# Attention scores from four row tiles into four banks, and a new order of steps

## The diff under test

The keys are stored without padding, [128, 4, 256] for each part: row group r of chunk c is head 4c + r. The scores of four heads are now matmuls of 32 rows on four row tiles, into four banks. ONE scores its 16 heads in one session, TWO 8 heads in each of two; a session waits until the maxima of the one before are read. The step "scores" is now PE's alone and "max" is VectorE's; "o_add" is split off "o_proj". The mask is turned once per tile, and the copies of the early maxima and sums ("keep") go away. The query parts are written whole (ONE) or in halves (TWO), instead of three chunks and one. The x turn of ONE waits until all maxima of the tile before it are taken; the router and rank results go to m_ps instead of a score bank. ScalarE's zero fill of the padding is gone.

```diff
-ONE, TWO, WIDE = Width(1, 4, 1, 2), Width(2, 2, 1, 3), Width(KTILES, 1, 4, 0)
+    def session(self, group):
+        return group * self.hpg * self.sessions // H
+    def score_at(self, h):
+        return h // 4 % max(1, DC // self.sessions) * self.keys
+ONE, TWO, WIDE = Width(1, 4, 1, 1, DC), Width(2, 2, 1, 2, DC // 2), Width(KTILES, 1, 4, H, DC)
...
-    ONE: """new scores 2, next x_turn, new p_turn 1, new pv 0, new keep, old o_turn,
-            new scores 3, old o_proj, new exp 2, new p_turn 2, new pv 1, new exp 3, old h_norm,
-            next q_proj, next q_rest, next mask_rest, new p_turn 3, old h_turn, new pv 2, next scores 0, next exp 0,
-            old router, next scores 1, new sums, new pv 3, next exp 1, new o_norm, next p_turn 0, old rank""",
-    TWO: """new scores 3, new p_turn 1, new exp 2, new scores 4, new pv 0, old o_turn,
-            new p_turn 2, new pv 1, new keep, old o_proj, new exp 3,
-            new scores 5, new p_turn 3, next x_turn, new pv 2, new exp 4,
-            new scores 6, new p_turn 4, next q_proj, new pv 3, new exp 5, old h_norm,
-            new scores 7, new p_turn 5, next q_rest, next mask_rest, new pv 4, new exp 6,
-            next scores 0, new p_turn 6, old h_turn, new pv 5, new exp 7,
-            next scores 1, new p_turn 7, old router, new pv 6, next exp 0,
-            next scores 2, next p_turn 0, new sums, new pv 7, next exp 1, new o_norm, old rank""",
+    ONE: """new p_turn 0, new exp 2, old o_turn, new max 3, new p_turn 1, new exp 3, new pv 0, old o_proj, old o_add,
+            new p_turn 2, new pv 1, new p_turn 3, next x_turn, old h_norm, next q_proj, next mask, new sums,
+            old h_turn, new pv 2, old router, next scores 0, next max 0, next exp 0, new pv 3,
+            next max 1, next exp 1, new o_norm, next max 2, old rank""",
+    TWO: """new p_turn 0, old o_turn, new exp 2, new max 3, new p_turn 1, new pv 0, new exp 3,
+            new p_turn 2, new pv 1, new p_turn 3, new scores 1, new max 4, new exp 4, new pv 2,
+            new max 5, new exp 5, new pv 3, old o_proj, new max 6, new exp 6, new max 7, new exp 7,
+            new p_turn 4, old o_add, next x_turn, new p_turn 5, new pv 4, old h_norm, next q_proj, next q_rest, next mask,
+            new p_turn 6, new pv 5, new p_turn 7, old h_turn, new sums, next scores 0, next max 0, next exp 0, new pv 6,
+            next max 1, next exp 1, old router, new pv 7, new o_norm, next max 2, old rank""",
...
-                            for i, j in PRODUCTS:
-                                ins = nc.tensor.matmul(bank[n % width.banks].rearrange("p (h k) -> p h k", h=width.hpg),
-                                                       q_part[i][:, h0 // 4 * P:(h0 // 4 + 1) * P],
-                                                       k_heads[j][:, h0:h0 + width.hpg, 0:width.keys],
-                                                       start=(i, j) == PRODUCTS[0], stop=(i, j) == PRODUCTS[-1])
+                            blocks = DC // width.sessions
+                            pe.wait_ge(q_ok, 4 * t + (n + 1) * blocks)
+                            for c in range(n * blocks, (n + 1) * blocks):
+                                at = width.score_at(4 * c)
+                                for i, j in PRODUCTS:
+                                    for row in range(4):
+                                        r = slice(row * DH, (row + 1) * DH)
+                                        ins = nc.tensor.matmul(bank[row][:, at:at + width.keys], q_part[i][r, c * P:(c + 1) * P],
+                                                               k_part[j][r, c, 0:width.keys],
+                                                               start=(i, j) == PRODUCTS[0], stop=(i, j) == PRODUCTS[-1])
...
-                for r, block in blocks(BIG):
-                    ins = nc.vector.tensor_copy(block, k_c[r])
-                ins.then_inc(k_big, counts)
+                big_k, small_k = (part[:, :, n * P:(n + 1) * P] for part in k_part)
+                nc.vector.tensor_copy(big_k, k_c).then_inc(k_big, counts)
                 dve.wait_ge(k_big, m + counts)
-                for (r, block), (_, of_big) in zip(blocks(SMALL), blocks(BIG)):
-                    ins = nc.vector.tensor_tensor(block, k_c[r], of_big.bitcast(F32), ALU.subtract)
-                return ins
+                return nc.vector.tensor_tensor(small_k, k_c, big_k.bitcast(F32), ALU.subtract)
```

More of the change, by code:

```diff
@@ L44 @@
 WIDE_KV = KTILES * P * DC
-KPAD = H * 2 * P
-KPAD_AT = WIDE_KV
-WT_AT = KPAD_AT + 2 * KPAD
+KEYS = DC * 2 * P
+KEYS_AT = WIDE_KV
+WT_AT = 2 * WIDE_KV
 BASE = 1
@@ L72, with __init__ @@
 class Width:
-    def __init__(self, ktiles, heads_per_group, chunks_per_group, ahead):
+    def __init__(self, ktiles, heads_per_group, chunks_per_group, sessions, q_cut):
         self.ktiles = ktiles
@@ L82, in __init__ @@
         self.chunks = self.groups * chunks_per_group
-        self.ahead = ahead
-        self.banks = ahead + ahead % 2
+        self.sessions = sessions
+        self.q_cut = q_cut
         self.slots = 4 if chunks_per_group == 1 else 1
-        self.scored = SCORED // self.groups
+        self.scored = SCORED // sessions
         self.turned = TURNED // self.chunks
@@ L120 @@
     WIDE: "new x_turn, new q_proj, "
-          + ", ".join(f"new scores {g}, new exp {g}, " + ", ".join(f"new p_turn {WIDE.cpg * g + c}, new pv {WIDE.cpg * g + c}" for c in range(WIDE.cpg))
+          + ", ".join(f"new scores {g}, new max {g}, new exp {g}, " + ", ".join(f"new p_turn {WIDE.cpg * g + c}, new pv {WIDE.cpg * g + c}" for c in range(WIDE.cpg))
                       for g in range(WIDE.groups))
-          + ", new sums, new o_norm, new o_turn, new o_proj, new h_norm, new h_turn, new router, new rank",
+          + ", new sums, new o_norm, new o_turn, new o_proj, new o_add, new h_norm, new h_turn, new router, new rank",
@@ L124 @@
 }
-ENTRY = """next x_turn, old o_turn, next q_proj, next q_rest, old o_proj, next mask_rest,
+ENTRY = """next x_turn, old o_turn, next q_proj, next q_rest, old o_proj, old o_add, next mask,
            old h_norm, next kv 0, old h_turn, old router, next kv 1, old rank,
-           next scores 0, next exp 0, next scores 1, next exp 1, next p_turn 0, next scores 2"""
-OLD_ALONE = "old o_turn, old o_proj, old h_norm, old h_turn, old router, old rank, old rows_end"
+           next scores 0, next max 0, next exp 0, next max 1, next exp 1, next max 2"""
@@ L132, in steps @@
+OLD_ALONE = "old o_turn, old o_proj, old o_add, old h_norm, old h_turn, old router, old rank, old rows_end"
 def steps(order, tiles):
@@ L140, in entry_order, with __init__ @@
 def entry_order(width):
-    left_out = [f"next kv {width.ktiles}", f"next scores {width.ahead}"]
+    left_out = [f"next kv {width.ktiles}", "next q_rest" if width.q_cut == DC else ""]
     return ",".join(entry for entry in ENTRY.split(",") if " ".join(entry.split()) not in left_out)
 class Chain:
-    def __init__(self, engine, sem, start, passed=None):
-        self.engine, self.sem, self.n, self.passed = engine, sem, start, passed
+    def __init__(self, engine, sem, start, passed=None, by=1):
+        self.engine, self.sem, self.n, self.passed, self.by = engine, sem, start, passed, by
     def __call__(self, ins):
-        ins.then_inc(self.sem, 1)
-        self.n = self.n + 1
+        ins.then_inc(self.sem, self.by)
+        self.n = self.n + self.by
         wait_apart(self.engine, self.sem, self.n, self.passed)
@@ L218, in build @@
         ln2 = sb("ln2", [P, 12])
-        neg_max = sb("neg_max", [P, H + 8])
-        row_sum = sb("row_sum", [P, H + 8])
+        neg_max = sb("neg_max", [P, H])
+        row_sum = sb("row_sum", [P, H])
         seen = sb("seen", [P, H])
@@ L253, in build @@
         k_wide = big[:, 0:WIDE_KV].rearrange("p (c k) -> p c k", c=DC)
-        mask_b = [bias_v[:, 0:TWO.keys], bias_v[:, TWO.keys:2 * TWO.keys]]
+        mask_b = bias_v[:, 0:TWO.keys]
         vals = {ONE: bias_v[:, 2 * TWO.keys:], TWO: bias_v[:, 2 * TWO.keys:], WIDE: big[:, WIDE_KV:2 * WIDE_KV]}
@@ L298, in build @@
         q_part = [q_r[:, (1 + i) * D:(2 + i) * D] for i in range(2)]
-        k_part = [big_r[:, KPAD_AT + i * KPAD:KPAD_AT + (i + 1) * KPAD] for i in range(2)]
-        k_pad = [part.rearrange("p (c j k) -> p c j k", c=DC, j=4) for part in k_part]
-        k_heads = [part.rearrange("p (h k) -> p h k", h=H) for part in k_part]
+        k_part = [big_r[:, KEYS_AT + i * KEYS:KEYS_AT + (i + 1) * KEYS].rearrange("p (c k) -> p c k", c=DC) for i in range(2)]
         part_w = [big_r[:, i * SHARED * WEXP:(i + 1) * SHARED * WEXP] for i in range(2)]
@@ L334, in build @@
         q_bank = {ONE: bank[2], TWO: m_ps[:], WIDE: m_ps[:]}
-        r_bank = {ONE: bank[3], TWO: m_ps[:], WIDE: m_ps[:]}
         mask_in, weights_in, small_in, shared_in = [sem(f"mask_in{i}") for i in range(2 * B)], [sem(f"weights_in{i}") for i in range(4)], sem("small_in"), sem("shared_in")
```

(94 more changed lines are left out.)

15 lines of the change are left out of this document (5 added, 10 removed).

## What the kernel has to compute

```python
x = x + attention(layernorm(x), ctx, ctx, mask)
#   Q, K, V = projections, 16 heads of 32
#   A = softmax(where(mask, -inf, Q K^T / sqrt(32)));  out = (A V) Wo + bo
x = x + experts(layernorm(x))
#   router, top 2 of 8 experts, gates = softmax of the two; plus 2 shared experts
```

## The kernel as it stood

| | before |
|---|---|
| time, median of 3 (lowest to highest) | 867.36 us (867.31 to 871.45) |
| the profiled execution, its span | 861.82 us, 860.0 us |
| PE busy | 751.7 us (87%) |
| PE weight loads busy | 608.2 us (71%) |
| DVE busy | 512.4 us (60%) |
| ACT busy | 243.7 us (28%) |
| POOL busy | 276.1 us (32%) |
| mean granted TensorE clock | 0.944 |

### Its profile

How to read it: one execution, slowest core, us unless ns; L and a number is a source line. 1 busy time by engine, 2 the same in 40 slices (tenths; PEclk the granted TensorE clock), 3 DMA queues, 4 the chain that set the end, 5 groups by cost and what they waited for, 6 DMA issues and landing times.

```text
span 860.0 us, 15370 instructions
## 1 busy us (share of the span) xinstructions
PE 751.7 (87%) x4194; PEld 608.2 (71%) x4195; DVE 512.4 (60%) x1611; ACT 243.7 (28%) x758; POOL 276.1 (32%) x275
## 2 busy tenths in 40 slices
PE   0679999995879999999996649999999998999996
PEld 0567777774668888888874527777777776888885
DVE  6445777674466565676652574444444447677775
ACT  3034444442025444444441002222222231000000
POOL 5322333332312232233311690951800005232230
PEclk9968999998899999999996679999999998999998
DMA  9340111111051010103002612753432323223232
GB/s 334 132 162 26 37 38 37 62 38 41 18 169 31 15 37 25 38 22 125 27 25 72 224 44 92 245 180 104 166 98 98 98 74 86 74 89 94 73 96 75
DMA packets 39487, 75.66 MB, mean 88 GB/s; under 512 B 7632, under 2 KB 13776, under 8 KB 38928
## 3 DMA queue, kind: packets, MB, share of 16 engines
q1 hardware_dynamic: 26688, 40.27, 14.3%
q0 software_dynamic: 7568, 25.43, 9.1%
q10 hardware_dynamic: 5184, 9.44, 3.0%
HBM read 48.65 MB, written 26.48 MB: 87 GB/s over the span
## 4 chain that ended last, share of the span: by engine, by line
PE 58%; DVE 6%; issue 5%; ACT 5%; POOL 0%; ACTq 0%; DVEq 0%; POOLq 0%
PE s_ps L891 12%; PE s_ps L927 9%; PE o_ps L944 5%; PE o_ps L824 4%; PE p_ps L816 4%; PE m_ps L760 3%; PE s_ps L785 3%; PE m_ps L911 3%; ACT probs L993 3%; PE m_ps L753 3%; PE o_ps L911 3%; PE s_ps L845 2%; PE m_ps L688 2%; PE p_ps L688 2%; DVE x_t L1075 1%
## 5 line engine op out<-in xcount | busy, mean ns | idle before, releaser
L993 ACT ACTIVATE probs<-probs,neg_max 128x128 f32<-128x128 f32 (+1 forms) x256 | 113.6, 446 | 65.8 <-DVE neg_max L1207 65.8
L891 PE MATMUL s_ps<-big_r,q_r 128*128 x432 | 105.4, 400 | 0.6 <-DVE q_r L1383 0.6
L785 PE MATMUL s_ps<-big_r,q_r 128*128 128x512 f32 x288 | 95.6, 443 | 7.7 <-DVE bias_v L1162 5.6
L824 PEld LDWEIGHTS o_ps<-bias_v,p_sb 128*128 128x128 f32 x768 | 98.4, 200 | 3.4 <-DVE o_h L1231 2.3
L824 PE MATMUL o_ps<-bias_v,p_sb 128*128 128x32 f32 x768 | 99.6, 275 | 0.0
L891 PEld LDWEIGHTS s_ps<-big_r,q_r 128*128 128x128 f32 x432 | 81.3, 191 | 23.6 <-issue 7.1
L1207 DVE CUSTOM_DVE_ANT_0 probs<-s_ps,bias_v 128x128 f32<-128x128 f32 (+1 forms) x256 | 77.8, 354 | 30.6 <-PE s_ps L785 21.5
L620 POOL DMA_INDIRECT expert_in<-h_sb,slot_u x32 | 32.9, 1029 | 182.6 <-DVE slot_u L1267 177.7
L927 PE MATMUL s_ps<-big_r,q_r 128*128 128x512 f32 x336 | 83.4, 405 | 2.6 <-DVE big_r L1312 1.9
L927 PEld LDWEIGHTS s_ps<-big_r,q_r 128*128 128x128 f32 x336 | 64.3, 195 | 17.0 <-DVE big_r L1312 2.7
L816 PE MATMUL p_ps<-ident,probs 128*128 128x128 f32 x384 | 62.3, 286 | 15.6 <-ACT probs L993 14.0
(11 more groups left out here) (222 smaller groups left out, 1305.7 us busy)
## 6 DMA issues: line engine op xcount, KB each, us to landing
expert_out<-probs ACTq DMA_DIRECT2D x36, 256.0 KB, 2.0
big<-in_L_ffn_routed_w_dram SPq DMA_DIRECT2D x12, 512.0 KB, 7.9
big<-in_L_ffn_routed_w_dram POOLq DMA_DIRECT2D x12, 512.0 KB, 6.0
x_sb<-expert_in SPq DMA_DIRECT2D x19, 256.0 KB, 2.6
xn<-expert_in SPq DMA_DIRECT2D x19, 256.0 KB, 2.8
x_sb<-in_x_dram SPq DMA_DIRECT2D x17, 256.0 KB, 2.6
big<-in_mask_BxSxS_bk_dram SPq DMA_DIRECT2D x4, 1024.0 KB, 9.4
out_dram<-acc SPq DMA_DIRECT2D x16, 256.0 KB, 2.0
```

The costliest lines, as they stand in the source:

```text
L785: ins = nc.tensor.matmul(bank[n % width.banks].rearrange("p (h k) -> p h k", h=width.hpg), q_part[i][:, h0 // 4 * P:(h0 // 4 + 1) * P], k_ ...
L824: ins = nc.tensor.matmul(o_ps[:, h * DH:(h + 1) * DH], p_sb[n % 2][:, k * P:(k + 1) * P], vals[width][:, tile_k * D + h * DH:tile_k * D + ...
L891: ins = nc.tensor.matmul(bank[k], row_part[k][i][:, c * P:(c + 1) * P], big_r[:, ds(at[k] + (ring_at[j] + c * 2 * F), 2 * F)], start=c == ...
L993: nc.scalar.activation(p, p, ACT.Exp, bias=neg_max[:, s:s + 1], scale=-1.0, accum_out=row_sum[:, s:s + 1]).then_inc(exp_ok, 1)
```

## Expected

The prediction took TensorE as the attention stage's limit. Eight 128-key tiles (middle +20 us), eight 256-key tiles (middle -12) and the key split (some 8 us less) gave about -1 us together: 866 us, range 842 to 890.

## Measured

New time over old: 1.1086, so slower.

The changed kernel takes 961.89 us (median of 4 runs, 957.13 to 966.15), the kernel before 867.34 us (864.06 to 871.45) beside it: the ratio is 1.1086 (1.1005 to 1.1167). The forecast was 866 us, 842 to 890. The profile was taken of the shortest execution; its span is 955.1 us.

The account below looks back on a forecast made before the run.

Parts of the forecast that it names:

- The worst case named, 885 us: Score matmuls of both batches: with serial weight loads at 0.10 us each, the kernel is slower, 885 us.
- The 48 score matmuls of 32 rows: Attention tiles: 2.6 to 4.8 us a tile; 256 keys save 1.4 to 3.6 us, 128 keys save 0.5 or lose 1.7.
- Two us more of waits in each 128-key tile: New order in 128-key tiles: 2 us more TensorE idle time, around the first maxima, the exponentials and the x turn.
- the forecast +1.5 to +3.7: Each of eight 128-key tiles, score matmuls and order together: +1.5 to +3.7 us, +12 to +30 in all.
- One us more in each 256-key tile: New order in 256-key tiles: some 1 us more TensorE idle time a tile.
- The cheaper split of the keys: Key split loses six of eight small operations: 3.7 us in each of three steps, some 8 us on the path.
- both sides were given the same chance: Whole kernel: faster 0.41, within half a per cent 0.18, slower 0.41.
- middle terms, +20, -12 and -8: Eight 128-key tiles +20 us, eight 256-key tiles -12 us, key splitting at the batch starts some 8 us less.

## Looking back

### Why the prediction was wrong

The main cause of the measured outcome (867 to 962 us) is the new order of steps. It leaves TensorE waiting several times a tile, and the clock falls from 2.4 to 1.2 GHz (granted 1.00 to 0.50) for much of each tile. In two tiles of 256 keys the mean granted clock went from 1.00 to 0.68 and a tile from 26.8 to 38.5 us. That the order does it and not the 32-row matmuls is shown by a kernel with the old padded keys and everything else of the change: it took 968.6 us. That the clock is what costs is shown by a kernel with useless transposes put into the waits: it took 908.9 us, 53 us less than the changed kernel, although work was only added. Moving one add of GpSimd as well, and taking out the transposes that it made needless, gave 898.3 us. So about 64 of 95 us hang on the clock and on that one overlap. In the other 31 us are the length of the waits, which the transposes cover but don't shorten, the transposes themselves (7.9 us of TensorE in a 256-key tile of the kernel with 908.9 us) and a clock that was still at 0.94 in such tiles. How these divide wasn't tried.

An estimate from the changed kernel's own trace agrees: a mean clock of 0.68 means that about 25 of the 38.5 us passed at the lower level, and at the upper one TensorE's work in them would have taken some 12 us less. The 4.6 us more of waits and the 4.4 us less of score matmuls in such a tile nearly cancel, so the clock is about as large as the whole 11.7 us by which the tile grew.

The Trainium skill, "TensorE: Matmul & The Clock Gate", section "What's actually happening", says that the throttled rate is the default and that activity releases it, by how busy the array has been recently. The trace agrees for the release: the output projection of 8 matmuls of 512 columns took 6.24 us and by its end the clock was back at 1.00.

Point by point:

- The clock had no term in the forecast. All of its durations were read near a clock of 1.00. This is the step that failed. The same eight matmuls of the output projection take 3.6 us at the upper level and 6.24 us where they begin at the lower; eight matmuls of 32 columns 0.98 and 1.75 us. The worst case named, 885 us, was built from serial weight loads and no clock, so even the range could not hold the result.
- The 48 score matmuls of 32 rows were priced at 2.6 to 4.8 us a tile, from 0.05 to 0.10 us for each weight load, one behind another (48 times 0.05 is 2.4, not 2.6). At the upper clock they take 1.5 us with 128 keys (136.18 to 137.68 us in a trace with transposes added) and 2 x 0.9 us with 256 keys (385.86 to 386.77 us in another). The term was mis-sized, and to the bad side; correcting it makes the miss larger. The scores of 8 heads and 256 keys from padded keys took 2.84 us, so the row tiles are 3.1 times as fast. The Trainium skill, "TensorE: Matmul & The Clock Gate", section "Measured speedup vs the span model", has 3.07 times for four row tiles of 32 rows and 512 columns, and the trace agrees, here with 256 columns.
- But this gain was worth little. With the row tiles put back to padded keys in the new order the kernel took 968.6 us, only 6.7 us more. In the profiled executions the difference lay at the two batch starts, and the tiles took the same time within 3 us in all. With transposes in the waits of both it was 29.7 us more, some 20 of them in the tiles. The mean clock was 0.882 with padded keys and 0.833 with row tiles, so the shorter sessions came with a lower clock.
- Two us more of waits in each 128-key tile were forecast. That was right in size: 3.4 us a tile against 1.1. With transposes added, at a clock of 1.00, the tile took 23.0 us against 19.5, inside the forecast +1.5 to +3.7, but by luck: the forecast had score matmuls that could cost up to 1.7 us more where they took 1.6 us less, and 5.0 us of transposes were in the tile.
- One us more in each 256-key tile was forecast. It was 4.8 us against 0.2. Three waits were missed: 2.0 us of the turn of the expert input for the query split, 1.5 us of the turn of the next input for the residual add, 1.1 us of the turn of the attention output for the slots. The first two arise because the new lists leave TensorE too little work behind the query projection (two turns of probabilities and one value step, 1.9 us) and behind the output projection (one turn of probabilities, 0.6 us). Part of the first is a collision that the new order brings: GpSimd's add of 512 columns starts just before VectorE's cast of half the query, which then takes 1.37 us and ends just behind the add, and 0.29 us alone. With that add moved the kernel took 947.7 us, 14 us less.
- The cheaper split of the keys was to give 8 us at the two batch starts. The first output tile came 3.5 us earlier, and the step from the last tile of the first batch to the first of the second took 66.5 us against 65.6. But these steps hold the new order and its clock too. In the new order, row tiles against padded keys brought the two starts forward by 10 us together, and 11 us with transposes added in both; that holds the cheaper split, the shorter first sessions and the fill of the padding that is gone, so the 8 us are not refuted.

That both sides were given the same chance came from a sum of -1 us (its middle terms, +20, -12 and -8, add up to 0) in which every term was taken at one clock. That the new order would cost waits was right; that these waits would bring the clock down was missing. Row tiles in the old order, which would show their worth where the clock holds, were not tried.

### What to carry to other kernels

Where TensorE is busy all the time at the upper clock, making its densest work cheaper or letting it wait one or two us more in each tile is not priced by the microseconds moved: look in the traces at hand at what TensorE did before each fall of the clock, and whether the change makes more of it (here waits, and narrow matmuls one behind another). A quick test is to put useless matmuls into the waits; if the kernel gets faster, the clock is what is being paid. And when steps are reordered, list which GpSimd and VectorE work now runs at the same time: here a cast of 0.29 us took 1.37 us.

### What the runs showed of the hardware

- The granted clock fell from 1.00 to 0.50 while PE was busy 1.00 of every microsecond, behind matmuls of 8 and 32 columns (from 388 to 391 us in the trace of the kernel with transposes that took 908.9 us). A busy share of 1.00 in the profile is no evidence that the clock will stay.
- A VectorE cast of 128 x 256 to fp32r took 1.37 us when it started 0.04 us behind a GpSimd add with two inputs, and ended 0.15 us behind the add's end; without the add it took 0.29 us. Casts of 128 x 512 took 1.15 and 0.43 us on average. The Trainium skill, "GPSIMD Engine Reference", section "Specifications", lists GpSimd's SBUF interfaces as shared with VectorE, with contention in some of VectorE's modes or when it has two SBUF inputs; the trace agrees in that this cast was held up.
- Four row tiles with fp32r operands ran a wave of four matmuls of 256 columns in 0.15 us (0.91 us for six waves), weight loads included.
- With 37 useless transposes added to each 128-key tile (the kernel that took 913.7 us), the clock was at 1.00 from 80 to 220 us, with TensorE busy 128.8 of 140 us and waits of 0.9 us in its tiles. Waits of that length alone did not bring it down.
- Behind the write of the last attention tile the changed kernel took 394.3 us against 400.5. The other kernels with the new order took 396.9 to 402.8 us there, so the 6.2 us are not shown to be a gain of the change.
